# Values and bands of four heads in one block of matmuls

**Profiler page.** The page is one execution under the profiler, slowest core; times in us unless marked ns, Lnnn a source line. Parts: engine busy times, 40 slices in busy tenths (PEclk is TensorE's granted clock), DMA queues, the critical chain, the costliest instruction groups (busy, mean ns, idle before and its releaser), DMA issues.

```text
span 1875.9 us, 39013 instructions
## 1 busy us (share of the span) xinstructions
PE 1545.3 (82%) x13100; PEld 1081.6 (58%) x13100; DVE 1206.6 (64%) x3421; ACT 876.8 (47%) x2103; POOL 871.8 (46%) x1291
## 2 busy tenths in 40 slices
PE   5986999699959996999699959995998685998540
PEld 3554667466736674667466736673676354776330
DVE  5665786677677756776677577766776652333453
ACT  2542674267426742674267426741673271665220
POOL 4763553455355534553455345534543202443664
PEclk7896999699979996999699979996999797999775
DMA  4930000000000000000000000000000000221221
GB/s 166 402 129 23 1 19 19 34 1 18 18 35 2 18 19 34 1 19 18 34 2 18 18 29 2 19 18 12 1 2 1 27 1 18 59 58 45 72 58 46
DMA packets 59922, 71.16 MB, mean 38 GB/s; under 512 B 9168, under 2 KB 50128, under 8 KB 59600
## 3 DMA queue, kind: packets, MB, share of 16 engines
q1 hardware_dynamic: 51408, 58.18, 9.1%
q0 software_dynamic: 4096, 8.40, 1.5%
q10 hardware_dynamic: 4224, 2.10, 0.4%
HBM read 31.15 MB, written 37.49 MB: 37 GB/s over the span
## 4 chain that ended last, share of the span: by engine, by line
PE 72%; DVE 12%; POOL 6%; issue 4%; ACT 4%; DMA 1%; SPq 0%; POOLq 0%; DVEq 0%; ACTq 0%
PE psa L657 9%; PE psa L673 8%; PE psb L768 8%; PE psb L747 7%; PE psa L644 6%; PE psb L759 5%; PE psa L894 4%; PE psa L682 4%; PE psb L849 3%; PE psb L831 3%; PE psa L915 2%; POOL sent L592 2%; POOL vp L618 2%; DVE x L1108 2%; DVE bandT L1156 1%
## 5 line engine op out<-in xcount | busy, mean ns | idle before, releaser
L524 POOL TENSOR_TENSOR pwin<-probT,second_sb 128x256 f32<-128x256 f32 x256 | 163.8, 640 | 526.4 <-DVE probT L1153 419.8
L932 ACT ACTIVATE prob<-psa,negmax 128x384 f32<-128x384 f32 (+3 forms) x512 | 268.1, 527 | 115.9 <-DVE negmax L1123 110.1
L1123 DVE TENSOR_REDUCE negmax<-psa 128x1 f32<-128x384 f32 (+3 forms) x512 | 251.4, 491 | 17.5
L657 PE MATMUL psa<-first_sb,prob 128*128 128x128 f32 x1280 | 242.5, 288 | 10.1 <-ACT probT L952 4.0
L1119 DVE TENSOR_TENSOR psa<-psa,corr 128x144 f32<-128x144 f32 (+1 forms) x512 | 157.6, 308 | 108.2 <-PE psa L644 101.7
L508 POOL TENSOR_TENSOR corr<-cN,second_sb 128x288 f32<-128x288 f32 (+1 forms) x256 | 198.3, 776 | 21.3 <-DVE psa L1119 13.8
L952 ACT ACTIVATE probT<-psa 128x128 f32<-128x128 f32 (+3 forms) x256 | 111.6, 436 | 204.8 <-PE psa L657 198.6
L657 PEld LDWEIGHTS psa<-first_sb,prob 128*128 128x128 f32 x1280 | 149.7, 143 | 88.2 <-issue 63.2
L516 POOL TENSOR_TENSOR corr<-corr,second_sb 128x256 f32<-128x256 f32 x256 | 186.5, 730 | 18.8
L673 PE MATMUL psa<-probT,vp 128*32 128x128 f32 x2560 | 190.3, 279 | 3.2 <-ACT ctx_all L939 3.2
L768 PE MATMUL psb<-p1T,v 128*128 128x128 f32 x1280 | 190.3, 279 | 0.7
(11 more groups left out here) (210 smaller groups left out, 2614.0 us busy)
## 6 DMA issues: line engine op xcount, KB each, us to landing
sent<-x SPq DMA_DIRECT2D x37, 512.0 KB, 14.0
qk_parts<-p SPq DMA_DIRECT2D x16, 384.0 KB, 2.9
qs<-qk_parts SPq DMA_DIRECT2D x192, 32.0 KB
ks<-qk_parts SPq DMA_DIRECT2D x192, 32.0 KB
ks<-sent SPq DMA_DIRECT2D x78, 64.0 KB, 1.7
sent<-ks SPq DMA_DIRECT2D x78, 64.0 KB, 1.6
we_sb<-in_we SPq DMA_DIRECT2D x1, 4352.0 KB, 16.3
x_sb<-in_x SPq DMA_DIRECT2D x8, 256.0 KB, 2.7
```

The lines of the kernel that those rows point to most:

```text
L524: ins = pool.tensor_tensor(pwin[:, p % 2, :, 0:P], probT[:, p % 2, :, t, :], nearT[:, 0:P].unsqueeze(1).broadcast_to([P, 2, P]), ALU.mult)
L657: ins = pe.transpose(psa[:, TB, P * j:P * j + P], prob[:, u // 2 % 2, u % 2, P * j:P * j + P], ident[:])
L932: act.activation(prob[:, u // 2 % 2, u % 2, 0:n], scores_at(u)[:, 0:n], ACT.Exp, bias=negmax[:, u // 2, u % 2:u % 2 + 1]).then_inc(exp_don ...
L1123: dve.tensor_reduce(negmax[:, u // 2, u % 2:u % 2 + 1], scores_at(u)[:, 0:n], AX.X, ALU.max, negate=True).then_inc(max_ready, 1)
```

**Timings so far.**

| what | before |
|---|---|
| median of 3 runs | 1878.0 us (1877.76 to 1880.37) |
| the profiled execution, its time and its span | 1877.65 us, 1875.9 us |
| PE busy | 1545.3 us (82%) |
| DVE busy | 1206.6 us (64%) |
| ACT busy | 876.8 us (47%) |
| POOL busy | 871.8 us (46%) |
| share of TensorE in the chain that ended last | 72% |
| values, L673 | 2560 matmul instructions, 190.3 us busy |
| bands, L682 | 1024 matmul instructions, 106.6 us busy |

**Task.**

```python
def _L0_attn_ref(x, W_q, W_k, W_v, W_o, b_o, rel_k, rel_v):      # x is 8 x 512 x 128
    q, k, v = ...                                                 # 16 heads of 8 channels
    rel_idx = jnp.clip(r[None, :] - r[:, None], -16, 16) + 16
    a_k = rel_k[rel_idx]
    a_v = rel_v[rel_idx]
    scores = jnp.einsum('bhid,bhjd->bhij', q, k) + jnp.einsum('bhid,ijd->bhij', q, a_k)
    scores = jnp.where(causal[None, None], -jnp.inf, scores)
    attn = jax.nn.softmax(scores / jnp.sqrt(jnp.float32(d)), axis=-1)
    ctx = jnp.einsum('bhij,bhjd->bhid', attn, v) + jnp.einsum('bhij,ijd->bhid', attn, a_v)
    return ctx.transpose(0, 2, 1, 3).reshape(b, n, h * d) @ W_o + b_o
...
x = _layernorm(x + _L0_attn_ref(x, ...))
x = _layernorm(x + _L0_ffn_ref(x, ...))      # receptance-gated feed-forward
x = _layernorm(x + _L1_attn_ref(x, ...))     # 8 query heads of 128, one key/value head
x = _layernorm(x + _L1_ffn_ref(x, ...))      # 8 experts of 352, top 2
```

**Modification.** The steps of the first attention now go by four heads (a "quad", two pairs) where values and bands are concerned: one step computes the values of four heads and right behind them their bands. Before, the steps `value` and `band` of each pair stood apart. probT and pwin have three buffers instead of two (HELD), cT moves into q1, so its own memory is gone, and the semaphores count quads. All order strings are new; one line of one of them is shown.

```diff
+QUADS = PAIRS // 2
+HELD = 3
...
+    a2 b5 a8 b1 a7 b1 a2 b1 a2 b2 a2 b2 a3 b2 a2 b2 a2 b1 a5 b3 a4 b3 a2 b2 a2 b1 a2 b3 a1 b2 a1 b1 a1 b2 a2 b1 a2
...
-        cT = sb("cT", [P, HALF, N])
         cN = sb("cN", [P, 2, TT, H0, R])
         corr = sb("corr", [P, 2, 2, WG, R])
         prob = sb("prob", [P, 2, 2, N])
-        pwin = sb("pwin", [P, 2, 2, WIN])
-        probT = sb("probT", [P, 2, 2, TT, P])
+        pwin = sb("pwin", [P, HELD, 2, WIN])
+        probT = sb("probT", [P, HELD, 2, TT, P])
         negmax = sb("negmax", [P, PAIRS, 2])
...
-        a1 = q1
+        a1, cT = q1, q1[:, 0:HALF, :]
...
         MAIN = [("score", 0), ("score", 1)]
-        for p in range(PAIRS):
-            MAIN += [("score", 2 * p + 2), ("turn", 2 * p), ("band", p), ("score", 2 * p + 3), ("turn", 2 * p + 1), ("value", p)]
-        MAIN += [("value", PAIRS)]
-        MAIN += [("band", PAIRS), ("band", PAIRS + 1)]
+        for k in range(QUADS):
+            MAIN += [("score", 4 * k + 2), ("turn", 4 * k), ("score", 4 * k + 3), ("turn", 4 * k + 1), ("value", k)]
+            MAIN += [("score", 4 * k + 4), ("turn", 4 * k + 2), ("score", 4 * k + 5), ("turn", 4 * k + 3)]
+        MAIN += [("value", QUADS)]
         LN = range(LN_PARTS)
         MAIN += [("post", i) for i in range(4)] + [("ln0", i) for i in LN]
         MAIN += [("post", i) for i in range(4, 8)] + [("ln1", i) for i in LN]
...
-            p = i - 1
-            return p // (2 * TT) - 1 if p % (2 * TT) == 0 and p else None
+            return i // TT - 1 if i % TT == 0 and i else None
+
+        def quads_before(b, p):
+
+            return units(b, QUADS, (p - HELD) // 2 + 1)
...
-                if p >= 2:
-                    pool.wait_ge(band_mm, units(b, PAIRS, p - 1))
-                ins = pool.tensor_tensor(pwin[:, p % 2, :, 0:P], probT[:, p % 2, :, t, :],
+                if p >= HELD:
+                    pool.wait_ge(band_mm, quads_before(b, p))
+                ins = pool.tensor_tensor(pwin[:, p % HELD, :, 0:P], probT[:, p % HELD, :, t, :],
                                          nearT[:, 0:P].unsqueeze(1).broadcast_to([P, 2, P]), ALU.mult)
                 if t:
-                    ins = pool.tensor_tensor(pwin[:, p % 2, :, P:WIN], probT[:, p % 2, :, t - 1, 0:R],
+                    ins = pool.tensor_tensor(pwin[:, p % HELD, :, P:WIN], probT[:, p % HELD, :, t - 1, 0:R],
                                              nearT[:, P:WIN].unsqueeze(1).broadcast_to([P, 2, R]), ALU.mult)
...
-            def values(b, p):
-                g, t, q, h, n, w0 = pair(p)
-                pe.wait_ge(pT_ev_a, units(b, PAIRS, p + 1))
-                pe.wait_ge(pT_ev_v, units(b, PAIRS, p + 1))
-                if p % (PAIRS // 2) == 0:
-                    pe.wait_ge(v_copied, units(b, 2, 2 * p // PAIRS + 1))
-                if p == 0 and b:
+            def values(b, k):
+                g, t = k // TT, k % TT
+                pe.wait_ge(pT_ev_a, units(b, PAIRS, 2 * k + 2))
+                pe.wait_ge(pT_ev_v, units(b, PAIRS, 2 * k + 2))
+                if k % (QUADS // 2) == 0:
+                    pe.wait_ge(v_copied, units(b, 2, 2 * k // QUADS + 1))
+                if k == 0 and b:
                     pe.wait_ge(x1T_ev, b)
-                elif p and p % (2 * TT) == 0:
+                elif k and t == 0:
                     pe.wait_ge(ctx_ev, units(b, G0, g))
                 for j in range(t + 1):
-                    for par in range(2):
-                        s = STRIP * (2 * q + par)
-                        ins = pe.matmul(psa[s:s + STRIP, XB, P * t:P * t + P], vp[:, j, h + par, :], probT[:, p % 2, par, j, :],
+                    for c in range(HG):
+                        p, s = 2 * k + c // 2, STRIP * c
+                        ins = pe.matmul(psa[s:s + STRIP, XB, P * t:P * t + P], vp[:, j, HG * g + c, :], probT[:, p % HELD, c % 2, j, :],
                                         start=(j == 0), stop=False)
                 ins.then_inc(val_mm, 1)
 
-            def bands(b, p):
-                g, t, q, h, n, w0 = pair(p)
-                pe.wait_ge(pwin_ready, units(b, PAIRS, p + 1))
-                for par in range(2):
-                    s = STRIP * (2 * q + par)
-                    ins = pe.matmul(psa[s:s + STRIP, XB, P * t:P * t + P], pick, pwin[:, p % 2, par, 0:P],
+            def bands(b, k):
+                g, t = k // TT, k % TT
+                pe.wait_ge(pwin_ready, units(b, PAIRS, 2 * k + 2))
+                for c in range(HG):
+                    p, s = 2 * k + c // 2, STRIP * c
+                    ins = pe.matmul(psa[s:s + STRIP, XB, P * t:P * t + P], pick, pwin[:, p % HELD, c % 2, 0:P],
                                     start=False, stop=(t == 0))
                 if t:
-                    for par in range(2):
-                        s = STRIP * (2 * q + par)
-                        ins = pe.matmul(psa[s:s + STRIP, XB, P * t:P * t + R], pick, pwin[:, p % 2, par, P:WIN],
+                    for c in range(HG):
+                        p, s = 2 * k + c // 2, STRIP * c
+                        ins = pe.matmul(psa[s:s + STRIP, XB, P * t:P * t + R], pick, pwin[:, p % HELD, c % 2, P:WIN],
                                         start=False, stop=True)
                 ins.then_inc(band_mm, 1)
...
-                if kind == "band":
-                    if i >= 2:
-                        bands(b, i - 2)
                 if kind == "value" and i:
                     values(b, i - 1)
+                    bands(b, i - 1)
                 if kind == "post" and i == 0:
...
-                    if i >= 4:
-                        act.wait_ge(val_mm, units(b, PAIRS, i // 2 - 1))
-                        act.wait_ge(pwin_ready, units(b, PAIRS, i // 2 - 1))
-                    act.activation(probT[:, i // 2 % 2, 0].rearrange("p j i -> p (j i)")[:, 0:n], psa[:, TB, 0:n],
+                    if i // 2 >= HELD:
+                        act.wait_ge(val_mm, quads_before(b, i // 2))
+                        act.wait_ge(pwin_ready, units(b, PAIRS, i // 2 - HELD + 1))
+                    act.activation(probT[:, i // 2 % HELD, 0].rearrange("p j i -> p (j i)")[:, 0:n], psa[:, TB, 0:n],
                                    ACT.Copy).then_inc(pT_ev_a, 1)
```

More of the change, by code:

```diff
@@ L70 @@
 TENSOR_ORDER = """
[L71 to L74, removed]
+    a2 b5 a8 b1 a7 b1 a2 b1 a2 b2 a2 b2 a3 b2 a2 b2 a2 b1 a5 b3 a4 b3 a2 b2 a2 b1 a2 b3 a1 b2 a1 b1 a1 b2 a2 b1 a2
+    b3 a1 b2 a1 b1 a2 b3 a1 b3 a1 b1 a1 b2 a2 b3 a3 b3 a2 b3 a1 b1 a1 b2 a2 b3 a3 b3 a1 b2 a1 b1 a2 b3 a4 b1 a1 b2
+    a6 b2 a2 b1 a1 b1 a1 b1 a1 b1 a2 b3 a6 b2 a1 b1 a5 b1 a2 b2 a2 b2 a2 b1 a5 b3 a3 b1 a1 b1 a2 b1 a5 b1 a2 b2 a1
+    b2 a1 b1 a2 b1 a1 b1 a1 b3 a3 b3 a1 b1 a1 b2 a2 b1 a2 b1 a3 b6 a2 b5 a6"""
 TENSOR_LAST = """
@@ L79 @@
 SCALAR_ORDER = """
-    b3 a1 b2 a5 b2 a6 b1 a12 b9 a1 b5 a3 b1 a2 b1 a1 b4 a3 b1 a2 b1 a1 b6 a5 b4 a1 b2 a5 b3 a1 b2 a5 b1 a10 b2 a6 b2
-    a3 b1 a3 b1 a9 b2 a5 b1 a1 b1 a5 b1 a1 b1 a5 b2 a1 b1 a3 b1 a3 b1 a3 b1 a2 b5 a1 b1 a5 b5 a1 b1 a5 b5 a1 b1 a5
-    b4 a1 b2 a5 b5 a1 b1 a3 b3 a2 b1 a1 b1 a3 b1 a3 b2 a4 b1 a2 b1 a3 b1 a2 b1 a7 b4 a6 b4 a22 b10 a9"""
+    b3 a2 b2 a13 b2 a5 b1 a12 b9 a6 b5 a3 b2 a2 b4 a2 b1 a1 b1 a1 b3 a2 b1 a1 b2 a4 b4 a1 b2 a1 b4 a2 b2 a2 b5 a3 b1
+    a2 b4 a2 b2 a2 b5 a3 b1 a2 b4 a3 b2 a5 b2 a1 b1 a2 b1 a1 b2 a5 b2 a1 b2 a4 b2 a5 b2 a2 b1 a1 b1 a1 b1 a4 b1 a4
+    b3 a1 b1 a4 b1 a3 b1 a2 b2 a3 b1 a1 b1 a1 b2 a4 b5 a3 b1 a2 b4 a4 b4 a6 b10 a9"""
 SCALAR_LAST = """
@@ L85 @@
 SCALAR_TAIL = """
-    b13 a8 b9 a8 b9 a8 b9 a8 b8 a32"""
+    b13 a8 b6 a8 b6 a8 b6 a8 b6 a8 b7 a8 b4 a16"""
 POOL_ORDER = """
-    b1 a2 b3 a191 b119 a10 b10 a7"""
+    a1 b1 a1 b3 a145 b119 a6 b10 a7"""
 POOL_LAST = """
@@ L91 @@
 POOL_TAIL = """
-    a4 b7 a8 b9 a8 b9 a8 b9 a8 b14 a26"""
+    a4 b7 a8 b6 a8 b6 a8 b6 a8 b6 a8 b9 a8 b8 a10"""
 VECTOR_ORDER = """
-    b2 a1 b3 a2 b1 a6 b4 a3 b2 a3 b2 a3 b2 a3 b1 a3 b4 a3 b4 a4 b2 a2 b4 a3 b2 a1 b4 a2 b2 a4 b3 a2 b3 a4 b2 a2 b1
-    a10 b2 a6 b1 a6 b3 a8 b1 a6 b2 a6 b3 a3 b1 a3 b1 a3 b1 a7 b3 a2 b3 a4 b4 a2 b2 a4 b3 a2 b3 a3 b2 a1 b2 a2 b2 a4
-    b3 a2 b3 a3 b2 a1 b2 a2 b2 a4 b3 a2 b1 a4 b2 a6 b3 a8 b1 a3 b1 a6 b5 a13 b7 a6 b2 a7 b3 a1 b1 a1 b1 a1 b1 a1 b2
+    b2 a2 b2 a4 b1 a8 b1 a7 b4 a2 b2 a3 b2 a2 b2 a2 b1 a5 b1 a2 b3 a2 b3 a3 b3 a4 b4 a1 b2 a3 b4 a3 b2 a3 b6 a1 b4
+    a3 b2 a2 b3 a2 b3 a2 b4 a2 b2 a3 b3 a2 b3 a2 b3 a3 b1 a2 b1 a2 b1 a2 b3 a3 b1 a2 b1 a2 b1 a4 b3 a3 b1 a3 b2 a6
+    b3 a2 b1 a2 b2 a3 b3 a5 b1 a4 b2 a4 b2 a1 b1 a1 b1 a2 b2 a1 b3 a2 b1 a2 b1 a4 b5 a6 b9 a4 b3 a1 b1 a2 b2 a1 b2
     a7"""
@@ L100 @@
 VECTOR_TAIL = """
-    b1 a1 b3 a1 b1 a2 b2 a2 b3 a1 b3 a4 b2 a1 b1 a2 b3 a1 b3 a4 b2 a1 b1 a2 b3 a1 b3 a4 b2 a1 b1 a2 b3 a1 b3 a4 b2
-    a1 b1 a2 b4 a1 b1 a24"""
+    b1 a1 b3 a1 b1 a2 b2 a2 b5 a1 b1 a4 b2 a3 b4 a5 b2 a3 b4 a5 b2 a3 b4 a5 b2 a3 b4 a5 b2 a1 b1 a2 b5 a5 b2 a1 b1
+    a11"""
 FIRST = [("ident", P), ("wk", C), ("wq", C), ("wv", C), ("bo", C), ("rel", R + 1), ("head", HG)]
@@ L223, in build @@
```

(16 more changed lines are left out.)

**Estimate beforehand.** TensorE was taken to set the pace in mid-iteration. Fewer block edges (19 to 38 us), against a few us of waits, made about 33 us off TensorE, 85% on the path, 28 us in all: 1850 us, between 1812 and 1877.

**After the run.** The kernel now needs 4.2% less time.

The changed kernel takes 1799.26 us (median of 4 runs, 1796.99 to 1801.14) against 1877.88 us before: a ratio of 0.9578, with a 95% interval of 0.9562 to 0.9595, or 78.6 us less. The profiled execution took 1800.14 us, its span is 1798.4 us.

A forecast was written before the change was run, and what follows sets the result against it.

The forecast's parts named there:

- TensorE as the bound: Mid-iteration: TensorE, busy 49.74 of 50 us, sets the pace, so what leaves its stream counts in some 80% of the span.
- How four strips stream: Values inside a block: only neighbours in different strips overlap, which already happens, so 53 ns between instructions stays; no gain.
- The forecast's other case: Values over four strips: full overlap down to roughly 38 ns, 2560 times 15 ns, would give another 38 us.
- The edges of blocks: Values and bands: 128 blocks instead of 512, 384 edges fewer at 0.05 to 0.1 us, 19 to 38 us of TensorE time.
- Its sum of 33 us: Whole kernel: about 33 us off TensorE, 85% of it on the path, 28 us in all.
- New waits: Bands follow their second pair's transposition by one pair instead of two: a few us of new waits likely.
- GpSimd's window: Bands: waits of some 0.4 us for windows or copies in 128 blocks, 51 us, ending near 1901 us; slower had 0.15.

**Why the prediction was right in direction and too small.**

In this part, an iteration is the time from the feed-forward of one sequence to that of the next, and a strip is the 32 partitions of PSUM, and so the 32 columns of the array, that one head's products write. The span falls into the time to the first feed-forward (152.4 us before, 174.4 after), seven iterations (186.9 us each before, 172.7 after) and a rest (415.5 and 414.8 us).

**TensorE as the bound, right.** The forecast held that TensorE sets the pace in mid-iteration and that what its stream loses is gained. TensorE was busy for 49.74 of 50 us there, and after the change an iteration takes 172.7 us instead of 186.9.

**How four strips stream: the step that failed, and the cause of the outcome.** The forecast took it that a float32 product is two instructions into one strip, that only neighbours in different strips overlap, that two strips already give this, and that a value instruction therefore stays at 53 ns inside a block. From start to start over the whole row of values it fell from 65 ns to 28; by the forecast's own working, from 53 ns inside a row to (0.86 - 0.27)/23 = 26. A block with four heads' values over three tiles and their bands takes 1.06 us, against 2.34 us in four pieces before; summed over all sizes that is 15.0 us in an iteration against 33.6. The main cause of the 78.6 us is that four heads' products stand together, so that TensorE runs four strips at once instead of two. What shows it: with the same blocks, buffers and orders, but the four heads' products added into two strips, the block of three tiles took 1.98 us, the iteration went back to 186.6 us and the kernel to 1904.5 us. The forecast's other case, four strips overlapping fully, had the right mechanism, but its floor of 38 ns was read from the 16-column products, which ran in two strips themselves; they now take 20 ns (0.16 us for 8).

The Trainium skill states in "TensorE: Matmul & The Clock Gate", Part 3 (Packing small matmuls), that tiles of 32 columns run concurrently in the array, measured there at 2.38 times for three. The traces here agree in kind: with two strips a value instruction takes 55 ns, with four 28.

**The edges of blocks, real on TensorE and small in time.** The forecast gave 19 to 38 us of TensorE's time to 384 block edges fewer, 0.05 to 0.1 us each. Its sum of 33 us stands above the middle of that range, with no term named for the difference. With joined blocks but two strips the blocks of an iteration sum to 27.8 us against 33.6: 5.8 us less for 48 edges fewer, 0.12 us each, or 46 us over eight iterations. Yet the iteration was as long as before (186.6 against 186.9 us). That run had an extra copy of ScalarE, up to 2.4 us, so joining is worth, net of all else that changed, between 0.3 and 2.7 us an iteration, 2 to 19 us over the seven.

**New waits, right in kind.** A few us of new waits were forecast, and 85% of what TensorE is spared was to reach the time. The blocks lost 33.6 - 15.0 = 18.6 us in an iteration and the iteration 14.1, or 76%. Of the missing 4.5 us, 3.8 stand before the transposes of the probabilities: idle time there rose from 10.1 to 44.5 us, 7.6 of it up to 175 us (5.3 to 12.9) and the other 26.8 in seven iterations. These are mostly waits for the copies to probT (41.5 of the 44.5 us), between transposes that now follow each other with less between them. They are not waits for GpSimd's window, which the forecast feared (TensorE has no idle time before the bands), and the third buffer alone gave a ratio of 1.0003.

**The first iteration, not foreseen.** The forecast had no term for the start. The first feed-forward begins 22.0 us later, with TensorE's granted clock at 0.53 from 50 to 150 us against 0.88 and 0.91, that is mostly at 1.2 instead of 2.4 GHz. There is no second list of steps in that iteration to fill the gaps. Three buffers alone left it at 153.6 us. With the products of the first two heads of a block ahead of those of the last two, in that iteration only, it was at 175.4. Putting the values and bands there back into pieces of two heads between the transposes took 5.9 us of waits for the copies to probT away and raised the clock at times, but the pieces themselves held TensorE for about 44 us instead of 26, and the first feed-forward came only 2 us earlier. The new order of steps on the other engines was not tested alone, and what moves the clock there was not found.

The sum as it came: 22.0 us lost, 7 times 14.1 = 99 gained, 0.7 in the rest, 77.5 us of span. The forecast had 28. The gain came out larger because of the faster streaming over four strips; the loss at the start worked the other way.

**What to carry to other kernels.**

Products of 32 columns should be put side by side over all four strips of the array, in one block and not in pieces of two strips; here that took a block from 2.34 to 1.06 us. The order inside the block mattered less than that all four were in it (15.0 us of blocks in an iteration, 17.9 and 23.6 in worse orders, 27.8 with two strips only). To cost such a block, ask how many strips can be busy in it at once: the distance between two instructions measured with two strips is no floor for four. And look at the first iteration on its own: here a steady gain of 14 us an iteration had 22 us at the start to pay for.

**What the hardware showed.**

TensorE does not keep matmuls of different strips in program order. With the products of a block's first two heads put ahead of the last two's, band instructions that stand behind all values in the program began at 783.21 us, ahead of value instructions at 783.25 and 783.36. With each head's products in a row, a block of 16 value instructions took 0.88 us instead of 0.85, but one of 32 took 2.66 instead of 1.28. "TensorE: Matmul & The Clock Gate" of the Trainium skill says in Part 3 (Packing small matmuls) that matmuls start and end strictly in program order; across strips these rows show otherwise for the starts, and they decide. So an experiment that only permutes the order inside a block does not take all of the overlap away. The output strips themselves have to be changed.

The first iteration ran at two clocks. From 65 to 75 us TensorE was granted 1.00 in the kernel before and 0.50 in the changed one:

```profile
55.00:65.00 10.00, 9.93 (x69) 5.90 (x70) 5.72 (x13) 4.47 (x8) 5.48 (x10) 0.63 1.02 416
65.00:75.00 10.00, 9.26 (x102) 6.12 (x102) 6.99 (x21) 5.50 (x13) 8.02 (x13) 1.00 1.03 415
```

```profile
65.00:75.00 10.00, 8.54 (x101) 6.06 (x93) 3.91 (x13) 2.89 (x8) 6.57 (x11) 0.50 1.03 418
```

The 102 and 101 matmuls are not the same work: VectorE did 21 instructions in that stretch against 13, and from 65 to 135 us TensorE had 717 matmuls before and 512 after. In the changed kernel the clock stayed at 0.50 to 0.67 from 45 to 155 us, with TensorE busy for 79 to 94% of each 10 us. In the kernel before it rose behind 10 us in which TensorE was busy for 9.93 us (55 to 65 us). No run here shows which of the two, the busy share or the clock, led the other.
